# The causal mask of a maxima pass as 26 more rows of the stacked queries and keys, and layer-norm scaling on ScalarE

## The chip, the cores and the metric

The kernel runs on one core of one Trainium2 chip. The metric is device time in microseconds (us), the median of three runs. The engines are TensorE (PE, with its weight loads as PEld), VectorE (DVE), ScalarE (ACT), GpSimd (POOL) and SyncE (SP, which here only issues DMAs). Each has its own instruction stream and meets the others through semaphores.

## What is computed

A small language-model layer over 16 sequences of 256 tokens, width 512: an n-gram embedding with RMS norm, then attention, then a quantised feed-forward block, each with a residual.

```
h = tok(x)
h = h + attn(layernorm(h))         # 32 query heads, 8 key heads, head size 16, rotary positions
    attn = einsum('bhqd,bhkd->bhqk', q, k) * SCALE
    attn = where(causal, -inf, attn); attn = softmax(attn, axis=-1)
    out = einsum('bhqk,bhkd->bhqd', attn, v) ... @ wo.T
h = h + ffn(layernorm(h))
```

The change lies wholly in the attention stage.

## The kernel before

Three stages follow each other with a barrier between them: embedding (`embed`), attention (`attend_stage`) and feed-forward (`ffn_stage`). Attention takes one sequence per iteration `i`, 18 iterations in all, as a software pipeline: iteration `i` projects sequence `i+1`, takes the row maxima of sequence `i`, does the softmax of `i-1` and the output projection of `i-2`. Every engine's program is written out by hand in this order; `schedule` peels two iterations, runs a hardware loop of two iterations per turn, and peels the rest.

Each iteration walks over eight head groups `g` (one key head and its four query heads each). For each group TensorE does, in this order:

- `scores_t(i-1, g)`: three 512-column matmuls, keys times queries, for the softmax (L896, L898). They write the banks that `exps` on ACT (L733) reads, and wait until the `exps` of the group before has read them.
- `values(i-1, g-2)`: sixteen matmuls with the exponentials (L910, L912), after POOL's `causal` (L643) has zeroed the triangle.
- `scores(i, g)`: the query-by-key scores whose row maxima DVE takes in two reductions (`maxima`, L1002 and L1005).

Queries and keys are stored as "stacks": 96 rows (`KROWS`) of six bf16 part products in `a_Q` and `a_K`, and in the softmax pass three more rows (`MROWS`), which hold minus the row maximum in `a_Q` (sent by `stack_maxima`, L767, from ACT's queue) and ones in `a_K` (a POOL memset, L667). In `scores` the causal mask is added by TensorE itself: before the score matmuls of a bank, a matmul with the identity `a_idb` and the mask `a_mask` (L869 with 512 columns, L878 twice with 256) writes the mask, and the score matmuls (L871, L880) accumulate onto it.

SP fills the stacks. `out_parts` writes the parts of a sequence to DRAM; `in_stacks`, called for each half of the heads, waits for that and issues 12 DMAs (six for `a_Q`, six for `a_K`, L576) on one queue; `scores` waits for the 12 of its half.

DVE also has `normed` (L982: the normalised x, two tiles of 128x512, in the groups 4 and 6) and the last line of `statistics` (L1060: a copy of mean and variance, 128x4, to where the feed-forward stage reads them).

## Time and profile before

| | |
|---|---|
| median of three runs | 1414.08 us (1411.45 to 1416.73) |
| profiled execution: its own time | 1414.18 us |
| profiled execution: span of the core | 1412.4 us, mean granted clock 0.963 |
| busy share | PE 91%, DVE 75%, PEld 61%, ACT 50%, POOL 38% |
| attention stage in the trace | 343 to 1039 us |
| period of one iteration of it | 38.45 us, the same from the fourth one on |

The profiled execution lies 0.1 us off the median, and its span 1.8 us below its own time; nothing in the change touches those 1.8 us. Share of busy time is an average over three stages with different limits: what this change is worth must be read in the attention stage, from what each engine waits for there.

### The profile page before, as it was taken

To read this page: it belongs to the slowest core of one execution; us is meant where nothing else is said; L and a number is where in the kernel's file an instruction comes from. 1 tells how busy PE (TensorE), PEld (TensorE's weight loads), DVE (VectorE), ACT (ScalarE), POOL (GpSimd) and SP (SyncE) were. 2 spreads that over 40 slices of the span, in tenths; PEclk is the share of its full clock that TensorE was granted. 3 is DMA by queue.
4 is the path that set the end of the run, shared out by engine and by line. 5 is a ranking of instruction groups with operands and counts; after the bars stand their busy time and mean duration, and the time that the engine had idled before them with its cause. 6 is when DMAs were issued, how large, how long until landed. Compare 5 with 4: busy or idle time off the path is not lost. (4 is left out here: it accounts for less than half of the span.)

```text
span 1412.4 us, 26435 instructions
## 1 busy us (share of the span) xinstructions
PE 1283.6 (91%) x8672; PEld 858.5 (61%) x8672; DVE 1060.3 (75%) x2008; ACT 700.7 (50%) x1016; POOL 539.0 (38%) x686
## 2 busy tenths in 40 slices
PE   5999999996788999999999999998649999999997
PEld 4887878885665666777777776665323444444442
DVE  4566575775558788988898888887458888888884
ACT  3523233222316566555555555564426666666664
POOL 6344333311436776666666666773300000000000
PEclk9999999998769999999999999999879999999999
DMA  7647565423494555666666665553044555555553
GB/s 255 223 141 242 121 223 137 148 93 133 97 221 75 102 121 118 119 114 118 130 130 130 109 111 113 117 106 65 34 146 109 134 138 130 134 143 128 127 126 97
DMA packets 187305, 185.64 MB, mean 131 GB/s; under 512 B 98672, under 2 KB 132720, under 8 KB 185712
## 3 DMA queue, kind: packets, MB, share of 16 engines
q1 hardware_dynamic: 176736, 156.87, 47.1%
q0 software_dynamic: 7680, 25.17, 6.7%
q10 hardware_dynamic: 2832, 2.89, 0.9%
q8 instruction: 30, 0.49, 0.1%
q14 instruction: 27, 0.22, 0.1%
HBM read 115.92 MB, written 47.19 MB: 115 GB/s over the span
## 5 line engine op out<-in xcount | busy, mean ns | idle before, releaser
L733 ACT ACTIVATE stage<-a_ps 128x1536 f32<-128x1536 f32 x128 | 185.7, 1451 | 74.7 <-PE a_ps L898 74.7
L643 POOL TENSOR_SCALAR_AFFINE_SELECT stage<-stage 128x512 f32<-128x512 f32 x256 | 159.2, 645 | 59.4 <-ACT stage L733 56.0
L1005 DVE TENSOR_REDUCE a_mx<-a_ps 128x4 f32<-128x1024 f32 x128 | 156.1, 1220 | 5.1 <-PE a_ps L880 5.1
L1311 PE MATMUL f_psA<-wgq,f_xq 128*128 128x512 bf16 x512 | 133.8, 384 | 24.4 <-DMA f_xq<-f_xb 12.6
L1290 ACT ACTIVATE f_th<-f_psA,f_sc 128x512 f32<-128x512 f32 x128 | 87.0, 680 | 93.4 <-PE f_psA L1311 93.2
L1311 PE MATMUL f_psA<-wuq,f_xq 128*128 128x512 bf16 x512 | 133.1, 383 | 0.0
L1367 DVE SCALAR_TENSOR_TENSOR f_hh<-f_th,f_psA 128x512 f32<-128x512 f32 x128 | 87.5, 683 | 54.7 <-ACT f_th L1290 52.8
L1323 PE MATMUL f_psD<-f_wdq,f_hq 128*128 128x512 bf16 x512 | 117.2, 382 | 6.4 <-DMA f_hq<-f_hs 6.3
L1002 DVE TENSOR_REDUCE a_mx<-a_ps 128x4 f32<-128x512 f32 x128 | 87.9, 687 | 35.5 <-PE a_ps L871 35.5
L253 PE MATMUL e_psY<-e_whi,e_xhi 128*128 128x512 f32 x384 | 107.2, 402 | 7.3 <-DVE e_xlo L366 7.3
L285 ACT ACTIVATE e_sq<-e_y 128x512 f32<-128x512 f32 x32 | 20.2, 632 | 185.3 <-DVE e_y L371 185.3
L366 DVE TENSOR_TENSOR e_xlo<-e_psT,e_xhi 128x512 fp32r<-128x512 f32 x96 | 60.4, 684 | 60.0 <-ACT e_xhi L274 60.0
L1311 PEld LDWEIGHTS f_psA<-wgq,f_xq 128*128 128x128 bf16 x512 | 46.9, 98 | 96.1 <-DVE f_hh L1367 24.5
L896 PE MATMUL a_ps<-a_Q,a_K 99*128 99x512 bf16 x256 | 78.7, 389 | 29.2 <-ACT stage L733 24.1
L253 PE MATMUL e_psY<-e_wlo,e_xhi 128*128 128x512 f32 x384 | 103.8, 392 | 0.0
L253 PE MATMUL e_psY<-e_whi,e_xlo 128*128 128x512 f32 x384 | 103.2, 391 | 0.0
L536 POOL TENSOR_TENSOR a_rot<-a_qe,a_cos 128x512 f32<-128x512 f32 (+1 forms) x45 | 55.4, 1231 | 124.4 <-ACT a_qe L719 124.4
L880 PE MATMUL a_ps<-a_K,a_Q 96*128 96x256 bf16 x512 | 96.3, 282 | 0.0
L1323 PEld LDWEIGHTS f_psD<-f_wdq,f_hq 128*128 128x128 bf16 x512 | 50.1, 98 | 68.6 <-issue 7.9
L1311 PEld LDWEIGHTS f_psA<-wuq,f_xq 128*128 128x128 bf16 x512 | 50.5, 99 | 61.7 <-issue 2.2
L1267 ACT ACTIVATE f_h<-f_hh,f_sc 128x1024 f16<-128x1024 f32 x64 | 73.0, 1142 | 28.7 <-DVE f_sc L1416 28.7
L910 PE MATMUL a_ps<-stage,a_V 128*32 128x256 f32 x1024 | 85.3, 395 | 1.4 <-POOL stage L643 1.4
(160 smaller groups left out, 2864.0 us busy)
## 6 DMA issues: line engine op xcount, KB each, us to landing
a_Q<-pq_scratch SPq DMA_DIRECT2D x192, 128.0 KB, 5.5
e_raw<-in_w_ffn SPq DMA_DIRECT2D x12, 1024.0 KB, 7.8
pq_scratch<-a_parts SPq DMA_DIRECT2D x32, 384.0 KB, 2.6
h_scratch<-e_h SPq DMA_DIRECT2D x32, 256.0 KB, 2.4
hb<-h_scratch SPq DMA_DIRECT2D x16, 512.0 KB, 5.8
stage<-h_scratch SPq DMA_DIRECT2D x16, 512.0 KB, 7.2
h_scratch<-stage SPq DMA_DIRECT2D x16, 512.0 KB, 6.5
f_hb<-h_scratch SPq DMA_DIRECT2D x32, 256.0 KB, 2.8
```

The source lines that it names most:

```text
L253: m = pe.matmul(psY[:, u % 2, :], a[:, u % 2, k, :], w[:, k, :], start=(n == 0 and k == 0), stop=(n == 2 and k == KC - 1))
L643: pool.affine_select(out=v, in_=v, compare_op=ALU.is_ge, fill=0.0, base=0, pattern=[[0, REP], [1, P]], channel_multiplier=-1).then_inc(cau ...
L733: act.activation(PR[:, g % 3, :], bank(TB, 3), ACT.Exp, scale=HD ** -0.5).then_inc(exp_set, 1)
L880: m = pe.matmul(bb[:, j, :], Q[0:KROWS, c, REP * g + 2 * b + j, P:2 * P], K[0:KROWS, c, g, :], start=False, stop=True, skip_group_check=True)
L896: pe.matmul(bank(TB + b), K[0:R, c, g, 0:P], Q[0:R, c, REP * g + 2 * b:REP * g + 2 * b + 2, :], start=True, stop=True)
L910: pe.matmul(o, V[:, c, 0, g, :], PR[:, g % 3, j * S:(j + 1) * S], start=True, stop=False, tile_position=(0, 32 * j), skip_group_check=True)
L1002: dve.reduce_max(mx[:, 0, REP * g:REP * (g + 1)], bank(SB).rearrange("p (h k) -> p h k", h=REP), axis=AX.X)\
L1005: dve.reduce_max(mx[:, 1, REP * g:REP * (g + 1)], bank(SB + 1, 2).rearrange("p (h k) -> p h k", h=REP), axis=AX.X)\
L1290: act.activation(th[:, n % 2, :], psA[:, GB + n % 2, :], ACT.Tanh, scale=sc[:, u, TG:TG + 1]).then_inc(th_set, 1)
L1311: m = pe.matmul(psA[:, b + n % 2, :], xq[:, u, k, :], w[:, k, n * D:(n + 1) * D], start=(k == 0), stop=(k == KD - 1))
L1323: m = pe.matmul(psD[:, :], hq[:, s, k, :], wdq[:, k, :], start=(k == 0), stop=(k == KF - 1))
L1367: dve.scalar_tensor_tensor(hh[:, u % 2, n * D:(n + 1) * D], th[:, n % 2, :], 1.0, psA[:, UB + n % 2, :], ALU.add, ALU.mult).then_inc(hh_se ...
```

## The change

It does six things.

1. The mask matmuls are gone. 26 more rows of the two stacks (`CROWS`, rows 99 to 124) hold numbers whose products are zero or a huge negative number where a key lies after the query; `scores` multiplies 125 rows instead of 96. `a_K` grows from 256 to 384 columns: the first 128 keys are repeated behind the 256, so that the second row of queries sees keys 128 to 383 in one piece of 256 columns.
2. Because `scores` now reads the rows 96 to 98 too, `in_stacks` first sends zeros into these rows of `a_Q`, and sends the repeated 128 keys as further DMAs: 19 per half instead of 12.
3. The 26 rows and the ones of `a_K` come from DRAM: two DMAs per buffer (`fixed_rows`), 29 rows of 6 KB and 26 rows of 16 KB; for buffer 0 behind the second sequence's h, for buffer 1 behind the first stacks. POOL's memset of `a_K` and the casts of mask and identity are gone.
4. `normed` for sequences from the third on moves from DVE to ACT, in the groups 4 and 6.
5. The copy of mean and variance (`spreads`) moves from DVE's tail to ACT, one iteration later, in group 1.
6. Some tiles are reused in place (`rden`, `spr`) to make room, and four iterations are peeled instead of two.

```diff
-                mk = mask[:, :].rearrange("p (o k) -> p o k", o=1)
-                pe.matmul(bank(SB), idb[:, :], mk.to_broadcast([P, REP, P]), start=True, stop=False, skip_group_check=True)
                 for j in range(REP):
-                    m = pe.matmul(bank(SB)[:, j * P:(j + 1) * P], Q[0:KROWS, c, REP * g + j, 0:P],
-                                  K[0:KROWS, c, g, 0:P], start=False, stop=True, skip_group_check=True)
+                    m = pe.matmul(bank(SB)[:, j * P:(j + 1) * P], Q[0:ROWS, c, REP * g + j, 0:P],
+                                  K[0:ROWS, c, g, 0:P], start=True, stop=True, skip_group_check=True)
                 m.then_inc(s_ps, 1)
...
-                for b in range(2):
-                    bb = bank(SB + 1 + b).rearrange("p (h k) -> p h k", h=2)
-                    pe.matmul(bb[:, :, P:2 * P], idb[:, :], mk.to_broadcast([P, 2, P]), start=True, stop=False, skip_group_check=True)
-                    for j in range(2):
-                        m = pe.matmul(bb[:, j, :], Q[0:KROWS, c, REP * g + 2 * b + j, P:2 * P],
-                                      K[0:KROWS, c, g, :], start=False, stop=True, skip_group_check=True)
+                for j in range(REP):
+                    m = pe.matmul(bank(SB + 1, 2)[:, j * S:(j + 1) * S], Q[0:ROWS, c, REP * g + j, P:2 * P],
+                                  K[0:ROWS, c, g, P:KCOLS], start=True, stop=True, skip_group_check=True)
```

```diff
-                for stack, d, w in ((Q, pq_d, REP), (K, pk_d, 1)):
...
-                    for r, a in enumerate(Q_PART if stack is Q else K_PART):
-                        sp.dma_start(dst[r * HD:(r + 1) * HD], src[a]).then_inc(stack_in[c][b], 16)
+                sp.dma_start(Q[KROWS:KROWS + MROWS, c, heads, :], zero_d).then_inc(stack_in[c][b], 16)
+                for r, a in enumerate(Q_PART):
+                    sp.dma_start(Q[r * HD:(r + 1) * HD, c, heads, :].rearrange("p (g t) n -> p g (t n)", t=REP), q[a])\
+                        .then_inc(stack_in[c][b], 16)
+                for r, a in enumerate(K_PART):
+                    rows = slice(r * HD, (r + 1) * HD)
+                    sp.dma_start(K[rows, c, half, 0:S], k[a]).then_inc(stack_in[c][b], 16)
+                    sp.dma_start(K[rows, c, half, S:KCOLS], k[a, :, :, 0:P]).then_inc(stack_in[c][b], 16)
+
+            def fixed_rows(c):
+
+                sp.dma_start(K[KROWS:ROWS, c, :, :].rearrange("p g n -> p (g n)"), k_rows_d).then_inc(rows_in[c], 16)
+                sp.dma_start(Q[KROWS + MROWS:ROWS, c, :, :].rearrange("p h n -> p (h n)"), q_rows_d).then_inc(rows_in[c], 16)
 
             def start():
                 sp.wait_ge(xn_set, QT)
                 load_h(1)
+                fixed_rows(0)
                 sp.wait_ge(xn_set, 2 * QT)
                 load_h(2)
                 out_parts(0, 0)
                 in_stacks(0, 0, 0)
                 in_stacks(0, 0, 1)
+                fixed_rows(1)
                 for n, w in enumerate((wgq, wuq)):
```

```diff
+            def normed(i, q):
...
+                act.activation(xn[:, q, :], hb[:, q, :], ACT.Identity, bias=m, scale=r).then_inc(xn_set, 1)
+
+            def spreads(i):
+                act.wait_ge(mv_set, i + 1)
+                act.sem_inc(held, 1)
+                act.activation(mvs[:, bass.ds(QT * i, QT), :], mv[:, :, :], ACT.Copy).then_inc(mvs_set, 1)
...
-                pool.memset(K[KROWS:KROWS + MROWS, :, :, :].rearrange("p c g s -> p (c g s)"), 1.0).then_inc(ones_set, 1)
...
-                link(dve.tensor_copy(mvs[:, bass.ds(QT * i, QT), :], mv[:, :, :]))
```

TensorE, group 1 of an iteration in the hardware loop (`scores_t`, then `scores`; `a_ps` are the PSUM banks). Before:

```order
L896 MATMUL a_ps<-a_Q,a_K 128x512 x2
L898 MATMUL a_ps<-a_Q,a_K 128x512
L867 ISA
L869 MATMUL a_ps<-a_mask,a_idb 128x512
L871 MATMUL a_ps<-a_K,a_Q 128x128 x4
L878 MATMUL a_ps<-a_mask,a_idb 128x2x128
L880 MATMUL a_ps<-a_K,a_Q 128x256 x2
L878 MATMUL a_ps<-a_mask,a_idb 128x2x128
L880 MATMUL a_ps<-a_K,a_Q 128x256 x2
```

The same place in the changed kernel:

```order
L918 MATMUL a_ps<-a_Q,a_K 128x512 x2
L920 MATMUL a_ps<-a_Q,a_K 128x512
L894 ISA
L896 MATMUL a_ps<-a_K,a_Q 128x128 x4
L902 MATMUL a_ps<-a_K,a_Q 128x256 x4
```

Three matmuls (512, 256 and 256 columns) have gone from each group; the number and the shapes of the others stay.

ScalarE in the changed kernel, from group 3's `odd_heads` to group 5's `exps` (`stage` holds the exponentials, L743; L780 is `normed`):

```order
L756 ACTIVATE a_un<-a_ps,a_pick 128x256
L757 ACTIVATE a_den<-a_ps,a_pick 128x256
L743 ACTIVATE stage<-a_ps 128x1536
L737 ACTIVATE a_parts<-a_rot 128x512
L776 ISA
L780 ISA
L780 ACTIVATE a_xn<-hb,stat 128x512
L740 REGISTER_ALU
L743 ACTIVATE stage<-a_ps 128x1536
```

Before, only a wait stood between `a_parts` and the next `stage`: one 128x512 activation has come between two exponentials here and one more in group 6.

SP, the loads of one half of the heads, before:

```order
L576 DMA a_Q<-pq_scratch 16x4x1024 x6
L576 DMA a_K<-pk_scratch 16x4x256 x6
```

and in the changed kernel (the pair L580, L581 comes six times):

```order
L574 DMA a_Q<-in_zero 3x4096
L576 DMA a_Q<-pq_scratch 16x4x1024 x6
L580 DMA a_K<-pk_scratch 16x4x256
L581 DMA a_K<-pk_scratch 16x4x128
```

Seven DMAs have been added to each half, one of them ahead of the six of `a_Q`, all on the queue on which `scores` waits.

## Rows read from the trace of the kernel before

**Rows 1.** Stretch: us, then PE, PEld, DVE, ACT, POOL busy, clock, DMA share, GB/s
```profile
639.00:677.00 38.00, 36.99 (x347) 26.82 (x343) 34.09 (x59) 22.05 (x31) 25.94 (x35) 1.00 0.61 118
...
384.00:409.00 25.00, 20.43 (x97) 12.68 (x98) 17.77 (x22) 2.39 (x5) 7.93 (x11) 0.50 0.94 265
```

**Rows 2.** Timeline of PE, group 3: start us, length us, line, tiles
```profile
663.33 0.60 PE L896 MATMUL a_ps<-a_Q,a_K 99*128 99x512 bf16 x2
...
664.88 0.39 PE L869 MATMUL a_ps<-a_mask,a_idb 128*128 128x512 bf16 x1
665.10 0.39 PE L871 MATMUL a_ps<-a_K,a_Q 96*128 96x128 bf16 x4
...
665.99 0.60 PE L896 MATMUL a_ps<-a_Q,a_K 99*128 99x512 bf16 x2
```

**Rows 3.** Timeline of ACT, the exponentials of one iteration (groups 0 to 4, 7)
```profile
656.70 1.45 ACT L733 ACTIVATE stage<-a_ps 128x1536 f32<-128x1536 f32 x1 [0.36 <-PE a_ps L898]
...
659.14 1.45 ACT L733 ACTIVATE stage<-a_ps 128x1536 f32<-128x1536 f32 x1 [0.48 <-PE a_ps L898]
...
661.50 1.45 ACT L733 ACTIVATE stage<-a_ps 128x1536 f32<-128x1536 f32 x1 [0.40 <-PE a_ps L898]
...
664.17 1.45 ACT L733 ACTIVATE stage<-a_ps 128x1536 f32<-128x1536 f32 x1 [0.91 <-PE a_ps L898]
...
666.84 1.45 ACT L733 ACTIVATE stage<-a_ps 128x1536 f32<-128x1536 f32 x1
...
674.84 1.45 ACT L733 ACTIVATE stage<-a_ps 128x1536 f32<-128x1536 f32 x1 [1.22 <-PE a_ps L898]
```

**Rows 4.** Timeline of PE, group 1 of the same iteration; brackets: idle before, releaser
```profile
658.20 0.60 PE L896 MATMUL a_ps<-a_Q,a_K 99*128 99x512 bf16 x2 [0.52 <-ACT stage L733]
```

**Rows 5.** Timelines of DVE and POOL; one group of the page
```profile
654.75 1.22 DVE L1060 COPY mvs<-a_mv 128x4 f32 x1
...
654.65 1.29 POOL L536 TENSOR_TENSOR a_rot<-a_qe,a_cos 128x512 f32<-128x512 f32 x1
...
L1290 ACT ACTIVATE f_th<-f_psA,f_sc 128x512 f32<-128x512 f32 x128 | 87.0, 680 | 93.4 <-PE f_psA L1311 93.2
```

**Rows 6.** Timeline of the start of the attention stage, DVE and POOL
```profile
343.95 4.28 DVE L982 TENSOR_SCALAR a_xn<-hb,stat 128x512 f32<-128x512 f32 x2 [1.19 <-PEq L77]
344.26 3.68 POOL L667 MEMSET a_K<- 3x4096 bf16 x1
...
353.68 1.00 DVE L982 TENSOR_SCALAR a_xn<-hb,stat 128x512 f32<-128x512 f32 x2
```

**Rows 7.** Timelines of SP and PE: stacks of sequences 0 and 1
```profile
397.15 0.36 SPq L565 DMA_DIRECT2D pk_scratch<-a_parts  x1
404.21 2.66 SPq L576 DMA_DIRECT2D a_Q<-pq_scratch  x6
...
385.47 0.61 PE L869 MATMUL a_ps<-a_mask,a_idb 128*128 128x512 bf16 x1 [6.19 <-DMA a_K<-pk_scratch]
...
424.31 0.38 PE L869 MATMUL a_ps<-a_mask,a_idb 128*128 128x512 bf16 x1
```

**Rows 8.** Timeline of PE in iteration 0: the second 256-column mask of a group
```profile
398.26 0.42 PE L878 MATMUL a_ps<-a_mask,a_idb 128*128 128x256 bf16 x1
398.48 0.63 PE L880 MATMUL a_ps<-a_K,a_Q 96*128 96x256 bf16 x2
```

**Rows 9.** Timelines of SP and PE; the page's DMA issues (KB, us to landing)
```profile
680.45 2.78 SPq L576 DMA_DIRECT2D a_K<-pk_scratch  x6
...
656.42 0.38 PE L869 MATMUL a_ps<-a_mask,a_idb 128*128 128x512 bf16 x1
...
a_K<-pk_scratch SPq DMA_DIRECT2D x192, 32.0 KB, 6.2
```

**Rows 10.** DMA traffic between 680.4 and 683.3 us, then between 695 and 698 us
```profile
DMA packets 231, 0.37 MB, mean 129 GB/s; under 512 B 48, under 2 KB 48, under 8 KB 231
...
DMA packets 619, 1.20 MB, mean 401 GB/s; under 512 B 32, under 2 KB 32, under 8 KB 619
```

More of the change, by code:

```diff
@@ L40 @@
 MROWS = 3
+CAUSAL, CROWS = 5, 26
+ROWS = KROWS + MROWS + CROWS
+KCOLS = S + P
 RMS_EPS, LN_EPS, Q_EPS = 1e-6, 1e-5, 1e-5
@@ L480, in attend_stage @@
         Q = sb("a_Q", [P, 2, NH, S], BF16)
-        K = sb("a_K", [P, 2, G, S], BF16)
+        K = sb("a_K", [P, 2, G, KCOLS], BF16)
         V = sb("a_V", [P, 2, QT, G, 2 * HD], F32)
@@ L524, in schedule @@
             start()
-            for i in range(2):
+            for i in range(4):
                 it(i, i % 2, i // 2)
-            with eng.Fori(0, (last - 1) // 2) as pair:
+            with eng.Fori(1, (last - 1) // 2) as pair:
                 it(2 * pair + 2, 0, pair + 1)
@@ L762, in second_maxima @@
                 act.activation(nm3[:, 1, :], nmr[:, :], ACT.Copy).then_inc(nm1_set, 1)
+            def normed(i, q):
+                if q == 0:
+                    act.wait_ge(h_in, 16 * i)
+                    act.wait_ge(xT_ps, i)
+                    act.sem_inc(held, 1)
+                r, m = (stat1[:, k, bass.ds(QT * i + q, 1)] for k in range(2))
+                act.activation(xn[:, q, :], hb[:, q, :], ACT.Identity, bias=m, scale=r).then_inc(xn_set, 1)
+            def spreads(i):
+                act.wait_ge(mv_set, i + 1)
+                act.sem_inc(held, 1)
+                act.activation(mvs[:, bass.ds(QT * i, QT), :], mv[:, :, :], ACT.Copy).then_inc(mvs_set, 1)
             def stack_maxima(i, c):
@@ L776, in start @@
                 high(2)
-                act.wait_ge(c_in, 64)
-                act.activation(mask[:, :], maskf[:, :], ACT.Copy).then_inc(const_set, 1)
-                act.activation(idb[:, :], idf[:, :], ACT.Copy).then_inc(const_set, 1)
                 project(0)
@@ L797, in it @@
                             part(i + 1, g - 3, 1)
+                    if has(i, 3, B + 2) and g == 1:
+                        spreads(i - 3)
+                    if has(i, 0, B - 2) and g in (4, 6):
+                        normed(i + 2, (g - 4) // 2)
                     if has(i, 1, B + 1) and g >= 3 and g % 2:
@@ L1055, in statistics @@
                 link(m)
+                if not (isinstance(i, int) and i == 0):
+                    dve.wait_ge(mvs_set, i)
                 for q in range(QT):
@@ L1107, in it @@
                             rotated(i + 1, g + 1)
-                    if has(i, 0, B - 2) and g in (4, 6):
-                        q = (g - 4) // 2
-                        if q == 0:
-                            dve.wait_ge(h_in, 16 * (i + 2))
-                            dve.wait_ge(xT_ps, i + 2)
-                        normed(i + 2, q)
                     if has(i, 1, B + 1) and g >= 3 and g % 2:
@@ L1442, in build_program @@
         mvs = sb("mvs", [P, NT, 2], F32)
-        attend_stage(nc, h_d, a["cos"], a["sin"], a["mask"], a["pick"], wq_d, wgq, wuq, idf, stat1,
+        attend_stage(nc, h_d, a["cos"], a["sin"], *(a[n].bitcast(BF16) for n in ("q_rows", "k_rows", "zero")), a["pick"], wq_d, wgq, wuq, idf, stat1,
                      pq_d, pk_d, h2_d, mvs, stage, hb)
@@ L1467, in shape_constants @@
     sin = np.tile(np.repeat(np.sin(angle).T, 2, axis=0) * sign, (P // HD, 1)).astype(np.float32)
-    mask = np.where(np.arange(P)[None, :] > np.arange(P)[:, None], np.float32(-1e30), np.float32(0.0)).astype(np.float32)
     row, half = np.arange(P) % 32, np.arange(P) % 32 // HD
@@ L1472, in shape_constants, with causal_rows @@
     pick = np.stack([half == 0, half == 1] + [(half == o) & lone[t] for o in range(2) for t in range(4)], axis=1)
-    return cos, sin, mask, pick.astype(np.float32)
+    return cos, sin, pick.astype(np.float32)
+def causal_rows():
+    first = CAUSAL * np.arange(CROWS)[:, None]
+    inside = np.arange(P)[None, :] - first
+    step = 25.0 * np.clip(inside, 0, CAUSAL - 1)
+    q = np.where(inside < 0, 2.0 ** 74, np.where(inside < CAUSAL, 2.0 ** (49.0 - step), 0.0))
+    k = np.where((inside >= 0) & (inside < CAUSAL), 2.0 ** (step - 50.0), 0.0)
+    q_rows = np.tile(np.concatenate([-q, -q], axis=1), (1, NH))
+    k_rows = np.concatenate([k, k, np.zeros_like(k)], axis=1)
+    k_rows = np.tile(np.concatenate([np.ones((MROWS, KCOLS)), k_rows]), (1, NKV))
+    zero = np.zeros((MROWS, NH // 2 * S))
+    return [np.ascontiguousarray(v.astype(np.float32)).view(np.uint16)[:, 1::2] for v in (q_rows, k_rows, zero)]
 def kernel(x, L0_tok_unigram_table, L0_tok_ngram_table, L0_tok_W, L0_tok_b, L0_tok_norm_w, L0_attn_wq,
```

45 lines of the change are left out of this document (22 added, 23 removed).

## The prediction

> **What bounds the kernel now.** I began with busy time by stretch, and stayed in the attention stage, where the whole change lies. Over one iteration PE is busy for 36.99 of 38 us and DVE for 34.09; ACT has 22.05 and POOL 25.94 [rows 1]. So PE sets the pace, and DVE is close behind it. The period is 38.45 us (in the table above), and there are fourteen iterations of the full kind (1 to 14).
>
> Then I read PE's timeline for one head group. From one `scores_t` to the next it takes 665.99 - 663.33 = 2.66 us with no idle time given [rows 2]. The 512-column mask takes 665.10 - 664.88 = 0.22 us of it [rows 2]. The two of 256 columns have half the columns each, 0.11 us, so the masks are 0.44 us of each group, 3.5 us of an iteration. If nothing else stood in the way, sixteen sequences would give back 56 us.
>
> But something does. The exponentials of ACT show it: they begin 2.67 us apart where PE also has `values` (664.17 to 666.84), but 2.44 and 2.36 us apart in the first two groups, where PE has no `values` and so less work [rows 3]. There PE stands idle until the exponentials are read, 0.52 us [rows 4]. This is a loop of its own: `scores_t` writes banks, `exps` reads them for 1.45 us, the next `scores_t` may start only then. Its length is 2.36 us whatever the masks cost. PE without masks would need 2.66 - 0.44 = 2.22 us, which is less. So this loop takes over, and the groups from 2 on gain about 0.3 us each instead of 0.44.
>
> **The change part by part.**
>
> *Masks, full iteration.* Between the exponentials of group 0 and group 7 lie 674.84 - 656.70 = 18.14 us [rows 3]. I rebuild the seven intervals. The first stays 2.44. Group 3 on ACT has an exponential, a `part` and two half-width activations, and the next exponential follows with no idle time given after 2.67 us [rows 3]: ACT itself fills this interval, of which I take off only the pipeline slack, 2.60. Group 4 gets the first `normed` on ACT (below), 2.46. The other four go by the loop, 2.36, with 0.04 more in group 5, where ACT is also almost full. The sum is 2.44 + 2.60 + 2.46 + 4 x 2.36 + 0.04 = 16.98, which is 1.16 us less. Behind the last exponential PE waits for nobody; there the last masks come off whole, 0.44 us. The saving is 1.60 us per iteration, 22.4 us over fourteen. Bounds: 3.52 us each, if the loop does not bind after all; and nothing, if ACT's additions eat it.
>
> *What the rest of the period does.* After the groups PE has the output projection and the next projection, without idle, and the change leaves them alone. DVE still has to follow: with 34.09 us busy less two `normed` and one copy it is at about 31, in a period of 36.85. POOL has about 26. Neither binds.
>
> *`normed` and the copy, DVE to ACT.* The copy of 128x4 takes 1.22 us, for four columns. It runs from 654.75 to 655.97, and POOL's multiplication from 654.65 to 655.94 [rows 5]: it looks held until POOL is done, rather than slow in itself. On ACT I price it at 0.2 to 0.3 us and a `normed` like the activation with a scale tile of the same size, 0.68 us [rows 5]. Group 1 on ACT has room for the former below 2.36; group 4 becomes exponential, `part` and `normed`, the 2.46 above. If the address computed at run time costs an ACT instruction as much as that DVE copy, 1 us more, group 1 and 4 grow by about 0.7 each: the saving falls to 0.2 us. DVE's own gain (some 2.8 us of its tail and middle) is worth nothing on the path, since PE leads; it hides behind PE, and if DVE led it would be worth all of it.
>
> *Start, POOL's memset.* The first two `normed` take 4.28 us, and a later pair 1.00 [rows 6]. The memset of `a_K` runs from 344.26 for 3.68 us, through the same time [rows 6]. PE's first transposes wait for this pair. Without the memset I take 3.0 us off; the other memset ends at 344.2, which costs the pair the rest of the 3.28.
>
> *Start, stacks of sequence 0.* PE waits 6.19 us for the last DMA of the first half [rows 7]. SP issues six such DMAs in 2.78 us [rows 9], 0.46 each; seven more cost 3.2 us here, in full.
>
> *Iteration 0.* Here the clock is at 0.50 [rows 1], the lower level of 1.2 GHz, and PE and DVE alternate: DVE's larger reduction waits for the masked matmuls. A 256-column mask takes 398.48 - 398.26 = 0.22 us at this clock [rows 8], two per group 0.41 to 0.44. Eight groups with a little less for the first give 3.1 us.
>
> *Start, sequence 1.* `fixed_rows(1)` is put ahead of the 4 MB of feed-forward weights and of the parts of sequence 1. Already before, SP waited from 397.15 to 404.21 for those parts behind the weights [rows 7]. Now SP reaches the weights some 4 us later (14 more DMAs, less the earlier start), and then needs 14 more DMAs itself. The parts land 4 us later if the fixed rows spread over all sixteen DMA engines (0.6 MB at 401 GB/s [rows 10] is 1.5 us), and 11 us later if a 29-row transfer of 178 KB goes through one engine at 401 / 16 = 25 GB/s, 7.1 us. Before, the first half was issued from 404.21 on and must have landed 2.8 + 2.8 us of issues and 6.2 us of landing later [rows 9], by 416 at the latest; PE came to it at 424.31 [rows 7]. Of these 8 us, 3.2 go to the added issues, 2 to 3 to PE's own earlier arrival, and 4 to 11 to the parts' delay. The landing of 6.2 us is one under load and probably shorter here, so PE waits between 0 and some 4 to 6 us; I take 2.
>
> The Trainium skill speaks on which end: DMA: Bandwidth & Descriptors, section "Why a DMA increments its semaphore by 16 and not by 1", says that a DMA runs on the largest number up to 16 that divides the row counts, so 29 rows go to one engine. No row here shows such a transfer; by that rule the wait is at the upper end, 4 us or more.
>
> *Steady stacks.* Nothing is added to the path as long as they are in time. Before, the last issue of the first half ends at 683.23 and lands 6.2 us later, 689.4 [rows 9]; `scores` of that sequence begins at 656.42 + 38.45 = 694.9 [rows 9], 5.4 us later. Now 3.2 us of issues come on top, about 1 us for 122 KB more at 129 GB/s [rows 10], and 0.6 us because the deadline moves up more than the parts do. Added up this leaves 0.6 us; if issues and transfers overlap (the transfers are the slower ones) some 3 us. Both are above nothing, but this is the thinnest cover in the change.
>
> *Iteration 15 and end.* Iteration 15 has masks but no `part` or `normed`: 2.0 us less. The last copy on ACT costs 0.2 us more.
>
> **Sum.** Start: -3.0 + 3.2 - 3.1 + 2 = -0.9. Full iterations -22.4, iteration 15 -2.0, end +0.2. Together -25.1 us, on the profiled execution's 1414.18, which is the median of 1414.08 for this purpose: 1389.
>
> **Rivals.**
>
> *The exponentials do not bind; PE's work does (5%).* Then each iteration gives 3.5 us, 53 us in sixteen, and with the start about 1360. Against it stands PE's wait for the exponentials in groups 0 and 1, where it had less to do.
>
> *ACT becomes the bound (10%).* The run-time address or a slow `normed` lengthens groups 1 and 4 by 0.7 us each. The loop gives 0.2 us, fourteen times 3 us; with the rest 1408. For it: that copy's 1.22 us. Against it: POOL's instruction ends within 0.03 us of the copy.
>
> *One DMA engine for 29 rows (part of the forecast).* By its own price it moves the sum from 1389 to 1391, since it happens once per buffer and the first buffer's is long hidden. That is the page's rule as a mechanism of this kernel; I give it 60% within my case.
>
> *The stacks come too late (11%, the slower side).* The place is `scores(g = 0)`, fifteen times. It decides from about 3 us beyond my overlapped estimate, for example if a 256-byte piece costs an engine much more than its bytes. At 6 us late beyond it, each period gets 3 us of wait against 1.6 us saved, +1.4 x 14 = +20: 1434 less the small terms. At 4.6 us beyond it nothing would change. For it: the queue is at its limit while the stacks load. Against: both ways of adding up leave some time.
>
> *Nothing changes (the gain is eaten by a wait not seen), 6%.*
>
> **How the numbers follow.** My own case has 68%, with 1382 to 1400. The range must leave out no more than 2 in 10: it goes down to 1376, which leaves out the full gain, and up to 1411, which takes in the case of ACT but not the slow stacks. A measurement of this kernel can tell about 0.5%, 7 us. Faster by more than that: my case, the full gain and half of the ACT case, 0.79. Within 0.5%: the other half and nothing, 0.10. Slower: 0.11.
>
> **What would show it.** Right: exponentials about 2.36 us apart in groups 1, 2 and 6, PE idle 0.1 us before each `scores_t`, period near 36.9, `normed` on ACT near 0.7 us, the copy near 0.2. First transposes at 345.3. Wrong: an idle time of PE before `scores(g = 0)` or `g = 4` with a DMA as releaser, in each iteration (stacks); exponentials with a full ACT before them in groups 1 and 4 (ACT); a period of 35 (no loop). In iteration 1 a wait of PE for `a_K` tells how the fixed rows travelled.

## The result, and the profile after

The changed kernel takes 1405.89 us (median of 20 runs, 1399.48 to 1412.45), the kernel before 1417.07 us (median of 20, 1411.45 to 1421.59). The ratio is 0.9925, 95% interval 0.9912 to 0.9939: 0.75% faster, about 11 us. The forecast was 25 us, 1.8%. The direction came, and less than half of the size.

The profiled executions have spans of 1412.4 us before and 1405.0 us after, 7.4 us apart. That is less than the 11 us between the medians: the profiled execution of the kernel before (1414.18 us) is 2.9 us faster than its median, that of the changed kernel (1406.71) 0.8 slower than its own. I cut them at the same instructions and hold each piece against the forecast's term:

| piece | forecast | measured | from |
|---|---|---|---|
| embedding stage, to POOL's first memset | 0 | +2.9 | 343.26 to 346.19 |
| from there to the first `scores` | -3.0 + 3.2 | -1.7 | 42.2 to 40.5 |
| iteration 0, `scores` to `turn_maxima` | -3.1 | -3.7 | 23.5 to 19.8 |
| period of iteration 1 | -1.6 + 2 | **+10.5** | 38.2 to 48.7 |
| 13 periods, iterations 2 to 14 | -20.8 | -15.9 | 500.0 to 484.0 |
| iteration 15 | -2.0 | -1.0 | 35.5 to 34.5 |
| behind it | +0.2 | +1.5 | |
| sum | -25.1 | -7.4 | |

Three of them carry the miss: the embedding stage, iteration 1, and the long row of full iterations. The last row is unresolved: from the end of iteration 15 on, five kernels whose code there is that of before (before, e3, e9, e10, e13) take 429.8 to 431.3 us in their traces.

**A full iteration.** The windows view of one iteration after the change (us, then PE, PEld, DVE, ACT, POOL busy with counts, clock, DMA share, GB/s), and of three short stretches in the next iteration:

```profile
640.00:676.93 36.93, 34.65 (x328) 24.37 (x327) 32.39 (x56) 23.28 (x34) 26.30 (x36) 1.00 0.74 131
695.00:697.50 2.50, 1.48 (x11) 0.83 (x11) 2.50 (x5) 2.02 (x4) 2.18 (x3) 1.00 0.62 143
697.80:700.90 3.10, 3.10 (x24) 1.33 (x23) 1.41 (x2) 2.16 (x4) 3.10 (x5) 0.52 0.95 362
701.50:705.00 3.50, 3.50 (x39) 1.68 (x41) 2.93 (x4) 2.71 (x5) 2.73 (x4) 1.00 0.00 0
```

The answer to [rows 1] is the first line: PE 34.65 of 36.93 us, 2.28 us idle where it had 1.01 in a window of 38.00 us. DVE went down from 34.09 to 32.39 and ACT up from 22.05 to 23.28. The period was forecast as 36.85 us. `turn_maxima` marks the end of each period on PE's timeline:

```profile
406.46 0.63 PE L941 MATMUL a_ps<-idf,a_mx 128*32 128x128 f32 x2
455.16 0.38 PE L941 MATMUL a_ps<-idf,a_mx 128*32 128x128 f32 x2
...
677.04 0.38 PE L941 MATMUL a_ps<-idf,a_mx 128*32 128x128 f32 x2
715.38 0.38 PE L941 MATMUL a_ps<-idf,a_mx 128*32 128x128 f32 x2
752.31 0.38 PE L941 MATMUL a_ps<-idf,a_mx 128*32 128x128 f32 x2
```

Ten of the 13 full periods take 36.4 to 37.4 us, most of them 36.93. Three take 38.3 (677.04 to 715.38), as much as before the change. Between the 36.93 and the 38.34 lies 1.41 us. PE's timeline in such an iteration tells where it goes (brackets: idle before, and what ended it):

```profile
695.20 0.60 PE L918 MATMUL a_ps<-a_Q,a_K 99*128 99x512 bf16 x2 [0.96 <-ACT stage L743]
...
697.65 0.82 PE L918 MATMUL a_ps<-a_Q,a_K 99*128 99x512 bf16 x2 [0.96 <-ACT stage L743]
...
698.83 1.10 PE L932 MATMUL a_ps<-stage,a_V 128*32 128x256 f32 x8
...
702.18 0.66 PE L932 MATMUL a_ps<-stage,a_V 128*32 128x256 f32 x8
```

PE stands idle for 0.96 us in each of the groups 0 and 1, where it stood 0.52 before [rows 4], since the masks that filled the time are gone. Then the granted clock is 0.52 for 3 us, the level of 1.2 GHz, and `values` takes 1.10 us in place of 0.66. Before the change the same place stayed at 1.00 throughout:

```profile
697.00:701.00 4.00, 3.51 (x36) 1.83 (x34) 3.96 (x7) 3.13 (x4) 4.00 (x7) 1.00 0.38 145
```

ACT's timeline answers to [rows 3]. The work that moved to ACT has the lengths that were forecast, the copy (L785) 0.20 us and a `normed` (L780) 0.81 to 0.83:

```profile
698.01 0.20 ACT L785 ACTIVATE mvs<-a_mv 128x4 f32 x1
...
704.87 1.46 ACT L743 ACTIVATE stage<-a_ps 128x1536 f32<-128x1536 f32 x1
706.20 0.65 ACT L737 ACTIVATE a_parts<-a_rot 128x512 bf16<-128x512 f32 x1
706.72 0.83 ACT L780 ACTIVATE a_xn<-hb,stat 128x512 f32<-128x512 f32 x1
707.42 1.46 ACT L743 ACTIVATE stage<-a_ps 128x1536 f32<-128x1536 f32 x1
...
709.80 1.46 ACT L743 ACTIVATE stage<-a_ps 128x1536 f32<-128x1536 f32 x1
711.15 0.81 ACT L780 ACTIVATE a_xn<-hb,stat 128x512 f32<-128x512 f32 x1
712.17 1.45 ACT L743 ACTIVATE stage<-a_ps 128x1536 f32<-128x1536 f32 x1 [0.21 <-PE a_ps L920]
```

The exponentials are 2.55 us apart over group 4 (704.87 to 707.42), 2.38 over group 5 and 2.37 over group 6: forecast 2.46, 2.40 and 2.36.

**The start.** The answer to [rows 6]: with the memset gone the first two `normed` take 1.00 us, and the transposes begin at 347.94, 1.75 us after the stage's start at 346.19, where it was 5.02 us.

```profile
346.88 1.00 DVE L1003 TENSOR_SCALAR a_xn<-hb,stat 128x512 f32<-128x512 f32 x2 [1.19 <-PEq L80]
347.94 1.97 PE L847 MATMUL a_ps<-idf,a_xn 128*128 128x128 f32 x8 [7.57 <-DVE a_xn L1003]
```

**Iteration 1.** PE's and SP's timelines answer to [rows 7] (DMA issues of SP stand under SPq, with the time that its queue was held by them):

```profile
386.71 0.61 PE L896 MATMUL a_ps<-a_K,a_Q 125*128 125x128 bf16 x4 [8.90 <-DMA a_K<-pk_scratch]
434.57 0.61 PE L896 MATMUL a_ps<-a_K,a_Q 125*128 125x128 bf16 x4 [12.63 <-DMA a_K<-pk_scratch]
...
392.69 0.28 SPq L585 DMA_DIRECT2D a_K<-in_k_rows  x1
393.01 0.33 SPq L586 DMA_DIRECT2D a_Q<-in_q_rows  x1
...
395.27 13.15 SPq L564 DMA_DIRECT2D pq_scratch<-a_parts  x2
408.46 3.69 SPq L564 DMA_DIRECT2D pk_scratch<-a_parts  x1
421.15 0.27 SPq L574 DMA_DIRECT2D a_Q<-in_zero  x1
```

PE waits 12.63 us for the stacks of sequence 1; the forecast was 2, with 6 as the upper bound. SP has issued the fixed rows at 393.0, and then its queue stands in the issue of two parts for 13.15 us. The stacks can only be issued from 421.15 on, 17 us later than the 404.21 of before. The DMA traffic of the stretch 409 to 421 us (40 slices of 0.3 us: busy tenths, then GB/s) shows what it stands for:

```profile
DMA  9998451212106950000000020000000000000000
GB/s 376 386 379 294 160 166 50 70 36 58 48 27 205 312 169 27 29 29 29 15 27 27 27 82 27 27 27 27 14 27 24 24 24 24 24 27 24 20 22 5
```

For most of the second half nothing runs but one stream of mostly 24 to 29 GB/s. That is about a sixteenth of the 401 GB/s of [rows 10]. The 29 rows were issued 20 us earlier, and no row says what this stream carries; e1 and e2 below tie it to them.

**The embedding stage.** Its code is the same, but POOL's first memset of the attention stage starts at 346.19 instead of 343.26.

### The profile page after: what moved, and what is told of

Same layout as the page of the kernel before. It is cut to its first block and busy times, and to the rows that moved or that the text cites. A ratio compares the mean times of both kernels' runs of the same rounds, so it can differ in the third digit from the quotient of the medians.

```text
span 1405.0 us, 25653 instructions
## 1 busy us (share of the span) xinstructions
PE 1244.3 (89%) x8288; PEld 816.3 (58%) x8288; DVE 1025.2 (73%) x1964; ACT 717.9 (51%) x1058; POOL 535.5 (38%) x685
## 5 line engine op out<-in xcount | busy, mean ns | idle before, releaser
L743 ACT ACTIVATE stage<-a_ps 128x1536 f32<-128x1536 f32 x128 | 186.2, 1455 | 59.2 <-PE a_ps L920 59.2
L1327 PE MATMUL f_psA<-wgq,f_xq 128*128 128x512 bf16 x512 | 133.7, 384 | 24.6 <-DMA f_xq<-f_xb 12.6
L902 PE MATMUL a_ps<-a_K,a_Q 125*128 125x256 bf16 x512 | 83.1, 288 | 5.7 <-DVE a_mx L1026 5.7
```

Of the source, the lines that this page charges most:

```text
L743: act.activation(PR[:, g % 3, :], bank(TB, 3), ACT.Exp, scale=HD ** -0.5).then_inc(exp_set, 1)
L902: m = pe.matmul(bank(SB + 1, 2)[:, j * S:(j + 1) * S], Q[0:ROWS, c, REP * g + j, P:2 * P], K[0:ROWS, c, g, P:KCOLS], start=True, stop=True ...
L1327: m = pe.matmul(psA[:, b + n % 2, :], xq[:, u, k, :], w[:, k, n * D:(n + 1) * D], start=(k == 0), stop=(k == KD - 1))
```

## The experiments

Times of one group below were taken on one chip beside the kernel before, with the 95% interval of the ratio.

| kernel | us | ratio to before |
|---|---|---|
| e1: K block of 32 rows | 1397.27 | 0.9852 (0.9825 to 0.9880) |
| e2: both fixed blocks early | 1397.78 | 0.9867 (0.9846 to 0.9887) |
| e3: before, without masks | 1403.69 | 0.9904 (0.9878 to 0.9930) |
| e4: after, `normed` and copy on DVE | 1411.26 | 0.9959 (0.9944 to 0.9973) |
| e5: e1 and e2 | 1397.22 | 0.9866 (0.9849 to 0.9883) |
| e6: e5 with filler | 1392.66 | 0.9826 (0.9808 to 0.9844) |
| e11: e6, short K transfers on ACT | 1392.35 | 0.9835 (0.9815 to 0.9856) |
| e12: e6, copy on DVE, two iterations written out | 1387.89 | 0.9810 (0.9787 to 0.9833) |

The kernel before stood at 1416.72 us beside e1 to e4, 1416.29 beside e5 and e6, 1413.89 beside e11, and 1414.75 beside e12. The others (e7 to e10, e13, e14) were run once, for their traces.

### Iteration 1: one slow transfer and the queue behind it

e1 pads the 29 fixed rows of K with three rows of zeros, which the matmuls don't read:

```
-  sp.dma_start(K[KROWS:ROWS, c, :, :]..., k_rows_d)
+  sp.dma_start(K[KROWS:P, c, :, :]..., k_rows_d)
...
+  k_rows = np.concatenate([k_rows, np.zeros((P - ROWS, NKV * KCOLS))])
```

> The changed kernel with the fixed rows of a_K padded from 29 to 32 rows (rows 96 to 127), nothing else. Theory A (one DMA engine carries the 29 rows, and all that is queued behind them on it, the weights and the parts of sequence 1, comes late): the rows now spread, PE's wait for a_K in iteration 1 falls from 12.6 us to 0 to 2 us, the time falls by 9 to 12 us against the changed kernel, ratio to before about 0.985. Theory B (it is late because seven more DMAs per half and the weights stand ahead of the parts, whatever the rows' number): the wait stays above 8 us, the ratio stays near 0.9925.

e2 leaves the rows as they are and moves the second block ahead of the parts and stacks of sequence 0:

```
   fixed_rows(0)
+  fixed_rows(1)
   sp.wait_ge(xn_set, 2 * QT)
...
-  fixed_rows(1)
```

> The changed kernel with both buffers' fixed rows sent right behind the second sequence's h, still 29 rows each. Theory A: the slow transfer now runs while nothing waits on that DMA engine (about 350 to 370 us), so the wait in iteration 1 falls to 0 to 2 us, ratio to before about 0.985. Theory B (number of DMAs and the weights): the weights leave only 0.7 us earlier, the wait stays above 8 us. A third possibility, that the doubled slow transfer now delays the parts of sequence 0, would show as a longer wait of PE at iteration 0, above 8.9 us.

More bytes are faster: with 32 rows the median falls by 8.6 us, from 1405.9 to 1397.3. The trace of e1 has no wait for a DMA in iteration 1. SP passes the first parts in 3.4 us, and is at the stacks at 413.18 instead of 421.15:

```profile
397.25 3.37 SPq L564 DMA_DIRECT2D pq_scratch<-a_parts  x2
...
413.18 0.27 SPq L574 DMA_DIRECT2D a_Q<-in_zero  x1
```

The same page and section of the Trainium skill that the forecast named, DMA: Bandwidth & Descriptors, "Why a DMA increments its semaphore by 16 and not by 1", has 29 rows go to one engine and 32 rows to sixteen. The traces agree: 24 to 29 GB/s with 29 rows, and no such stretch with 32.

The traces show one slow stream behind the 29 rows and none behind 32; that it is one engine is inferred from its rate.

e2 gets the same 8 us in the other way. The slow transfer runs while PE has other work, and PE's wait in iteration 1 is 0.28 us:

```profile
425.65 0.40 PE L896 MATMUL a_ps<-a_K,a_Q 125*128 125x128 bf16 x4 [0.28 <-DMA a_K<-pk_scratch]
```

So it is the slow transfer in that place, and not the bytes or the count of DMAs. e5 takes both.

> Changed kernel with both mends together: the K block of fixed rows padded to 32 rows, and both sequences' fixed rows sent before the second sequence's parts. If one slow transfer, and the queue that stands still behind it, is the whole of the lost start, the second mend has nothing left to give: the time is that of either alone, 1396 to 1398 us. If the early transfer also cost the first stacks something (their wait was 9.83 us against 8.90), the padded one gives that back: 1395 to 1396 us, with a wait of about 9 us for a_K in iteration 0 and none in iteration 1.

Once one is done the other has nothing left: 1397.2 us. Iteration 1 takes 36.73 us in its trace, where the forecast without any wait would have 36.6.

### The clock: 0.96 us of idle time, twice

The traces of the changed kernel, e1, e2, e5 and e8 all have some periods of 38.3 among those of 36.93. The mean clock over the 20 runs of the changed kernel goes with its time: 1399.48 us at 0.957, 1412.45 at 0.948. e6 takes e5 and computes the second tile's scores of groups 0 and 1 twice, with the same values into the same bank:

```
-  for j in range(REP):
+  for j in list(range(REP)) * (2 if g < 2 else 1):
       m = pe.matmul(bank(SB + 1, 2)[:, j * S:(j + 1) * S], Q[0:ROWS, c, REP * g + j, P:2 * P],
```

> The kernel with both mends, and the scores of the second tile in groups 0 and 1 computed twice (same values into the same bank), which fills TensorE's idle there with 4 more matmuls of about 0.1 to 0.17 us each. Theory A (the granted clock falls to its lower level in some iterations because TensorE stands idle 0.96 us in each of groups 0 and 1, and each fall costs 1.4 us): no iteration of 38.3 us is left, all steady ones take 36.9 us, and the time falls by 3 to 5 times 1.4 us, to about 1391 us. Theory B (the clock falls by something else, such as the load of the whole core): the periods of 38.3 us stay, the time stays or rises by up to 16 x 0.4 us.

1392.66 us: 4.6 us less than e5, for more work. All of the periods of the iterations 4 to 13 are 36.92 to 36.94 us. The same holds in e11, e12 and e14, which all have the filler. The clock of the loop is 1.00, where it was 0.98 in e5 (windows view, e5 first, then e6):

```profile
483.00:931.00 448.00, 420.58 (x3907) 293.65 (x3905) 388.41 (x661) 278.02 (x406) 316.06 (x420) 0.98 0.69 128
```

```profile
483.20:925.70 442.50, 425.68 (x4003) 300.92 (x4002) 386.16 (x661) 278.02 (x406) 315.81 (x421) 1.00 0.71 130
```

PE's idle time before `scores_t` in groups 0 and 1 is back at about 0.5 us there:

```profile
648.94 0.60 PE L918 MATMUL a_ps<-a_Q,a_K 99*128 99x512 bf16 x2 [0.52 <-ACT stage L743]
```

The five timed runs of e6 all have the clock 0.962, those of e5 0.952 to 0.958. That filling this idle time keeps the clock up in this loop is shown. Why it falls only in some iterations is not: 3 of 13 in the changed kernel and e1, 4 in e2 and e5, 1 in e8. Nor is it known how short the idle time has to be. In e3 below the two are 0.96 and 0.72 us, and after a fall at 504 us the clock stays at 1.00 in the ten periods from 525 us on; in e4 it falls once beside 0.96 and 0.70 us.

### Masks and moved work, one at a time

e3 is the kernel before without its three mask matmuls; the maxima are then over all keys.

```
-  pe.matmul(bank(SB), idb[:, :], mk.to_broadcast([P, REP, P]), start=True, stop=False, ...)
...
-      pe.matmul(bb[:, :, P:2 * P], idb[:, :], mk.to_broadcast([P, 2, P]), start=True, stop=False, ...)
```

> The kernel before with only the three mask matmuls per group left out, so the row maxima are taken over all keys; normed, copy, stacks and their DMAs as before. My account: the period falls from 38.45 to about 36.9 to 37.2 us by the masks alone (the exponentials' loop of 2.36 us binds, not PE's 2.22), iteration 0 gives 3 to 3.7 us, and without the startup waits the time is about 1390 (ratio 0.982 to 0.984). If DVE with its normed and copy were the next bound instead, the period would stay above 37.5 and the ACT move would be what the changed kernel lives from.

e4 is the changed kernel with `normed` and the copy on DVE, where they were before.

> The changed kernel with normed and the copy of mean and variance back on DVE, in the groups and place of before. My account: DVE's work is hidden behind the exponentials' loop, the period stays within 0.3 us of 36.93, the time within 4 us of the changed kernel (ACT loses its part in groups 4 and 6, worth 0.1 to 0.2 us per iteration the other way). Rival: DVE binds once the masks are gone, the period rises by 1 to 2 us and the time by 15 to 28 us, back to that of before.

Without masks and with nothing moved the period is 37.57 us, 0.88 less than before. The whole change has 36.93. So up to 0.64 us of each iteration comes from the work that moved to ACT, of which the forecast said that it is worth nothing on the path. e3 takes 1403.69 us, no more than the whole change, where 1390 was expected: in its trace the clock falls in one more iteration (39.86 us), and iteration 1 takes 40.62 us.

e4 points the same way with a smaller number. From 647 us on its periods alternate between 36.97 and 37.59 us, and one is 38.85 at the clock 0.96: about 0.3 us more than 36.93 on average, what was expected at most. It is 5.4 us slower than the changed kernel, but of the 4.4 us between their traces 3.3 lie in iteration 1 (52.0 against 48.7 us), so the loop accounts for the smaller part. The moved work is worth between 0.3 and 0.64 us per iteration, and the two runs don't tell where between. The exponentials of e3 tell where its time goes (ACT's timeline, groups 0, 1, 6 and 7):

```profile
654.51 1.45 ACT L733 ACTIVATE stage<-a_ps 128x1536 f32<-128x1536 f32 x1 [0.36 <-PE a_ps L895]
656.95 1.45 ACT L733 ACTIVATE stage<-a_ps 128x1536 f32<-128x1536 f32 x1 [0.48 <-PE a_ps L895]
...
669.00 1.46 ACT L733 ACTIVATE stage<-a_ps 128x1536 f32<-128x1536 f32 x1
671.71 1.45 ACT L733 ACTIVATE stage<-a_ps 128x1536 f32<-128x1536 f32 x1 [1.25 <-PE a_ps L895]
```

Up to group 6 they come 2.36 to 2.58 us apart, as forecast. The last interval is 2.71, with ACT waiting for PE. DVE's timeline of e3, and PE's last row below, show why: DVE has no idle time there, its first `normed` takes 1.55 us, and PE waits 0.32 us for the maxima behind it. That happens once in each of the ten periods from 525 us on.

```profile
667.07 1.55 DVE L979 TENSOR_SCALAR a_xn<-hb,stat 128x512 f32<-128x512 f32 x1
...
669.15 1.21 DVE L1002 TENSOR_REDUCE a_mx<-a_ps 128x4 f32<-128x1024 f32 x1
```

```profile
670.41 0.61 PE L877 MATMUL a_ps<-a_K,a_Q 96*128 96x256 bf16 x4 [0.32 <-DVE a_mx L1002]
```

From the first to the last there are 17.20 us against 18.14 in [rows 3], 0.94 less, and the rest of the period gives nothing back. With `normed` on ACT the groups take 17.06 us (647.44 to 664.50 in e6), and the rest gives the other 0.44. In e3 the second `normed` (672.79) stands ahead of the last group's maxima, which end at 675.35, right before `turn_maxima` at 675.40.

e7 asks what is left of a group. It is e5 with exponentials over 1024 of the 1536 columns; it leaves out work that the result needs, and serves for its trace alone.

```
-  act.activation(PR[:, g % 3, :], bank(TB, 3), ACT.Exp, ...)
+  act.activation(PR[:, g % 3, 0:2 * 512], bank(TB, 2), ACT.Exp, ...)
```

> The kernel with both mends, whose exponentials leave out the last third of their columns (1024 of 1536 computed; the sums over the second half of the keys' rows then use what was in the buffer). An exponential falls from 1.45 us to about 1.0 us. Theory A (what is left of a group is the loop from exponentials to the next group's scores, with ScalarE ahead of TensorE): the period falls from 36.9 us to 34 to 35 us, TensorE waits no longer for ScalarE, and the clock stays up throughout. Theory B (TensorE itself fills the group after the masks are gone): the period stays within 0.5 us of 36.9.

The period falls to 35.79 us (657.26 to 693.05), by 1.14, not to 34 or 35. The first two intervals between the exponentials (638.78, then as below) are 2.02 and 1.94 us, 0.42 and 0.43 less than with the long exponentials (2.44 and 2.37 in e6). In the groups with `values` four of the five are 2.22 to 2.23, and one is 2.38:

```profile
640.80 1.02 ACT L743 ACTIVATE stage<-a_ps 128x1024 f32<-128x1024 f32 x1 [0.48 <-PE a_ps L920]
...
642.74 1.02 ACT L743 ACTIVATE stage<-a_ps 128x1024 f32<-128x1024 f32 x1 [0.24 <-PE a_ps L920]
...
644.96 1.02 ACT L743 ACTIVATE stage<-a_ps 128x1024 f32<-128x1024 f32 x1 [0.64 <-PE a_ps L920]
```

2.22 us is the time that the forecast gave for PE without masks (2.66 - 0.44). So in the changed kernel the loop through the exponentials binds, as forecast, and PE's own work is 0.14 us per group shorter. The trace has no 38-us period either.

### The start

e8 is the changed kernel with a memset of 3 x 3840 elements, of a buffer not yet in use, where the kernel before set its ones.

> Changed kernel with one more GpSimd memset at the start of the attention stage, of 3 partitions x 3840 bf16 elements of a buffer that isn't in use yet, where the kernel before set the ones of the K stack. Theory A (the memset is on the path, as it holds the sine products and by the shared port the first VectorE instructions): the first transposes come 3 to 3.5 us later after the stage's start (1.75 us in the changed kernel, 5.02 us in the one before), and the whole is 1 to 3.5 us slower. Theory B (another part of the change, such as the norm on ScalarE, gave that start): it stays at about 1.8 us.

The transposes start at 350.85, 4.82 us after the stage's start at 346.03, against 1.75 without: 3.07 us for one memset on an engine that PE doesn't wait for. Of these the first `scores` keep 1.95 us (42.47 us after the stage's start against 40.52). The one timed run takes 1408.9 us, within the range of the changed kernel, so the whole time says nothing. DVE's two `normed` beside it take 4.07 us and not 1.00:

```profile
346.72 4.07 DVE L1005 TENSOR_SCALAR a_xn<-hb,stat 128x512 f32<-128x512 f32 x2 [1.19 <-PEq L80]
...
347.04 3.47 POOL L679 MEMSET a_parts<- 3x3840 bf16 x1
```

e11 takes e6 and has ACT issue the twelve short K transfers of iteration 0, beside SP.

> The best kernel so far (fixed rows padded to 32 and sent early, filler in groups 0 and 1; 1392.7 us), with the 12 short K transfers of iteration 0 (columns 256 to 384) issued by ScalarE in place of SyncE. Theory A (what the change added ahead of the first scores is issue time of SyncE, 0.47 us for each of the 6 more transfers of a half): the first scores come about 2.8 us earlier (388.4 - 347.5 = 40.9 us after the stage's start, now about 38), total about 1390 us. Theory B (the wait is for the data's landing, bound by the bytes and the 16 partitions they go to): the first scores move by less than 1 us, and the time stays at 1392 to 1393 us.

The first `scores` come 40.8 us after the stage's start (348.23 to 389.02), in e6 40.9 (347.49 to 388.39), and the time stays. A better measure is the time from the first stack DMA's issue to the first `scores`: 12.82 us in e11, 13.14 in e6. The last issue of the first half comes some 2 us earlier in e11, and the `scores` only 0.3. So issuing on SP does not set PE's wait for the first stacks. These are single traces, and they scatter: the same time is 9.3 to 11.7 us in the five kernels with 12 DMAs per half, and 11.2 to 13.9 in the ten with 19, all issued by SP. That puts the price of the seven DMAs at about 2 us (2.4 in the pair of before and after), whatever it is a price of.

### The embedding stage: four iterations written out

The attention stage begins at 346.0 to 348.1 us in eight traces with the change, and at 343.3 in two without. Two things could reach back: the three new input arrays, and the edit of `schedule` that writes out four iterations instead of two. e9 is the kernel before with the arrays alone:

```
-  cos=cos, sin=sin, mask=mask, pick=pick)
+  cos=cos, sin=sin, mask=mask, q_rows=q_rows, k_rows=k_rows, zero=zero, pick=pick)
```

> Kernel before, with the three new input arrays of the changed kernel declared and filled but read by nobody. Eight traces of kernels with the change start the attention stage at 346.0 to 348.1 us, two without it at 343.3, though the embedding's code is the same: its waits for gathered rows and for the sums come 1 to 2 us later. Theory A (the added arrays shift where the others lie in the chip's memory, and its transfers take longer): the stage starts at 346 to 348 us here too. Theory B (something in the program, such as its length): it starts at 343.3.

e10 is the kernel before with that edit alone:

```
-  for i in range(2):
+  for i in range(4):
       it(i, i % 2, i // 2)
-  with eng.Fori(0, (last - 1) // 2) as pair:
+  with eng.Fori(1, (last - 1) // 2) as pair:
```

> Kernel before, with four iterations of the attention loop written out ahead of the loop in place of two, and nothing else. Theory A (placement of the input arrays): the attention stage starts at 343.3 us as before. Theory B (the longer program, whose instructions are loaded beside the embedding's gathers): it starts at 346 to 348 us. From the attention stage on nothing changes by either: periods of 38.45 us.

POOL's timeline, e9 and then e10:

```profile
343.06 0.95 POOL L665 MEMSET a_V<- 128x1024 f32 x1 [55.95 <-POOLq L77]
```

```profile
347.83 0.95 POOL L665 MEMSET a_V<- 128x1024 f32 x1 [55.97 <-POOLq L77]
```

With the written-out iterations alone the stage begins 4.6 us later, though the embedding ends before they run. The periods of e10 stay at 38.45 and its span is 1416.7 us, 4.3 more than before. In the DMA view of the embedding (0 to 343 us: packets, MB, share of 16 engines) the queue of the gathers has the same work and takes longer, before, then e10:

```profile
q0 software_dynamic: 7680, 25.17, 27.4%
```

```profile
q0 software_dynamic: 7680, 25.17, 31.6%
```

The share is 26.5 to 27.4% in the four kernels with two iterations written out, and 29.6 to 31.8% in all twelve with four or six. There is one trace of each kernel, and the 20 runs of the kernel before spread over 10 us, so a single start is weak evidence; that the two groups do not overlap is the evidence.

Does it grow with the program? e13 is the kernel before with six iterations written out.

> Kernel before, with six iterations written out ahead of the loop in place of two. If the gathers' extra time grows with the program's length, the attention stage starts later than with four (347.8 us), at about 352 us. If it depends on where something comes to lie, and not on how much there is, any value between 343 and 348 us can come out.

The stage begins at 345.44, 2.2 us late and not 9, and the one timed run (1414.89 us) is not slower than the kernel before beside it (1414.75). So it doesn't grow with length; what it depends on is open.

e12 takes the edit back in the best kernel. The four iterations are there because `spreads(i - 3)`, the copy on ACT, has to be left out in the first three. With the copy on DVE two are enough.

```
-  if has(i, 3, B + 2) and g == 1:
-      spreads(i - 3)
...
+  link(dve.tensor_copy(mvs[:, bass.ds(QT * i, QT), :], mv[:, :, :]))
...
-  for i in range(4):
+  for i in range(2):
```

> The kernel with filler and both mends (1392.7 us), with the copy of the statistics back on VectorE and, as that allows, two iterations written out ahead of the loop in place of four. Theory A (the four written-out iterations cost the embedding stage 3 to 5 us, the copy on VectorE little): the attention stage starts at 343.3 us in place of 347.5, the periods stay within 0.2 us of 36.93, total 1388 to 1390 us. Theory B (the copy on VectorE is the part of the moved work that matters, about 0.4 us an iteration): the stage starts at 343.3 but periods are 37.3 to 37.6 us, total 1393 to 1398 us.

e14 is its control, with four iterations and the copy on DVE.

> The kernel with filler and both mends, four iterations still written out, with the copy of the statistics alone back on VectorE (the normalised x stays on ScalarE). Against the short program this shows the copy by itself: the attention stage starts at 346 to 348 us, and the periods are those of the short program, 36.9 us if the copy is free, 37.3 or more if it is not.

e12 takes 1387.89 us, 26.9 less than the kernel before beside it: the fastest kernel here apart from e7, which leaves work out. e6 was 23.6 less than its own, and the intervals of the two ratios overlap, so 2 to 5 us between them is a likely gain and not a sure one. The stage begins at 343.47, and the periods are 36.93 us in e12 and e14 alike (PE's timeline, e12):

```profile
662.36 0.38 PE L938 MATMUL a_ps<-idf,a_mx 128*32 128x128 f32 x2
699.28 0.38 PE L938 MATMUL a_ps<-idf,a_mx 128*32 128x128 f32 x2
```

The copy's place makes no difference to the period: what the moved work gives there comes from `normed`. e14 begins the stage at 343.78, only 0.5 us later than the kernel before and not at 346 to 348 as expected, though its gathers have the share of 29.6%. So four iterations don't always cost 3 to 5 us: twelve traces with four or six have +0.5 to +5 us, four with two have -0.2 to +0.2. And e14's one timed run is 1392.6 us, 4.7 more than e12, with only 0.3 us of that in the stage's start: that the gain of e12 lies in the embedding stage is not shown.

## Why the prediction was right in direction and wrong in size

**What bounds a full iteration: right.** Loop through the exponentials at 2.36 us, PE's own 2.22 below it (e7 shows 2.22), `normed` on ACT lengthening group 4. Period 36.93 for 36.85. That the number came out so close is partly luck: two errors cancel. The masks were priced at 1.60 us and alone give 0.88 (e3), since the 0.44 us "whole" behind the last exponential do not come while DVE has `normed`. DVE's gain was called worth nothing, and gives 0.3 to 0.64.

**"I take 2" for PE's wait in iteration 1: the step that failed, by 10.6 us.** The working had the right mechanism, with 60% on it. For one DMA engine its own terms add up to 8 to 9 us: 11 of delay of the parts, 3.2 of issues, 2 to 3 of PE's earlier arrival, less 8 of slack. It cut this to 6 at most, since the landing would be shorter, and then took 2, as if the 60% case were the unlikely one. The rival "one DMA engine" was priced at 2 us more than the sum; it is worth 8 to 9 in the median (e1, e2).

Counted from the stage's start, the first stack DMA of sequence 1 leaves 14.0 us later than before (60.95 to 74.96), where 11 were forecast; with 32 rows (e1) it leaves 4.1 us later, as forecast for that case. PE comes 5.3 us earlier, not 2 to 3. From the first stack DMA to PE's start 13.4 us pass, where the forecast allows up to 15.0. Before, PE came 20.1 us after that first DMA; 14.0 and 5.3 off leave 0.8, and the 12.6 us of wait are the rest of the 13.4. So the slack ran out in the first two terms. The first is more than the transfer's own 7.1 us and the 4 us of SP's later arrival, because the queue behind it stands as well: SP is held for 13.15 us in issuing the parts, the second feed-forward weight lands after 24.8 us (13.2 before), and two parts after 13.8.

**The clock: missing.** The working took the idle time in groups 0 and 1 as free ("The first stays 2.44"), because PE waits for ACT there anyway. It is free at the higher clock. But taking the masks away nearly doubled it, to 0.96 us twice within 2.5 us, and in some iterations the clock falls to the lower level for 3 us. Three such iterations cost 3 x 1.41 = 4.2 of the 4.9 us missing in the 13 periods. e6 gets 4.6 us back in the median.

**Stacks in the steady loop: right.** The rival on the slower side, stacks too late at each `scores`, did not come, though the cover was thin. In the whole stage PE waits three times for a K stack, in iterations 0 and 1 and for 1.56 us in iteration 15 (the view of waits: us in total, times, longest):

```profile
PE a_ps L896 <- DMA a_K<-pk_scratch: 23.1, 3, 12.6
```

**The edit of `schedule`: not priced.** The table has +2.9 us for it in the profiled execution, and e10 alone has 4.6. The cause behind it stays open, and e14 shows that it can be as little as 0.5.

**The start: right in the memset (-3.27 at the transposes for -3.0), near in the DMAs, wrong in their cause.** The first stack DMA leaves 4.1 us earlier after the stage's start (32.26 to 28.15), and from there to the first `scores` it takes 2.4 us more (9.95 to 12.37), where 3.2 were forecast. e11 speaks against issue time as the reason.

**Iteration 15: -1.0 for -2.0**, small and unresolved. Transfers set part of its length: PE waits 5.08 us for row maxima before, and 3.17 us for them and 1.56 for a K stack after. The four kernels whose code there is that of before (before, e9, e10, e13) take 34.65 to 35.66 us.

**Small slips in the working.** The rival of the full gain has "53 us in sixteen" where 3.5 x 16 is 56; 53 is fifteen. The chances of "faster" add up to 0.78, not 0.79, and those of "within" to 0.11. Neither moves the forecast.

With the slow transfer and the idle time mended and two iterations written out, e12 is 26.9 us faster than the kernel before beside it; the forecast was 25.1. That the two are close does not prove the sum: it counted 2 us of wait and 3.2 of DMAs against the gain, and e12 also has the copy back on DVE.

## What to carry to other kernels

A DMA that runs on one engine cost more here than its own length: what was issued behind it on the same queue stood still, so count its rows first, and pad them or put it where nobody needs the queue. When work is taken off a fast engine that then waits in its place, look at its clock before calling the idle time free; cheap filler can be faster than nothing. And an edit that only writes more code out seems to have cost time in a stage that runs before it: compare the stages that the change doesn't touch as well.

## What the runs showed of the hardware that was not expected

- A memset of 3 partitions on POOL stretches two DVE operations on fp32 beside it from 1.00 to 4.07 us (e8). A copy of four columns takes 1.22 us on DVE beside a POOL multiplication [rows 5], 0.17 us on DVE while POOL stands idle (at 961.06 us in the kernel before), and 0.20 us on ACT.
- The granted clock of PE falls to the level of 1.2 GHz for 3 us in 1 to 4 of the 13 full periods (changed kernel, e1, e2, e5, e8) with two idle times of 0.96 us that are 2.4 us apart, and in none of the loop with two of about 0.52 (before, e6, e11).
- In the twelve kernels with more iterations of a later stage written out, the gathers of an earlier one take 8 to 16% more of the DMA engines' time than in the kernel before, for the same packets and bytes (29.6 to 31.8% against 27.4%).
